# Four convolution layers on eight cores: offset convolutions and coefficients moved, the dense stage reordered, group statistics and one convolution from split operands, the first softmax moved forward

### Which function is being tuned?

```python
# layer 0: deformable bottleneck
h = relu(bn(conv1x1(x, w1)))                       # 1024 -> 256
off = conv3x3(h, w_off) + b_off                    # 18 offsets per pixel
h = relu(bn(einsum(bilinear_sample(h, off), w2)))  # 9 taps, 4 corners each
x = relu(bn(conv1x1(h, w3)) + x)                   # 256 -> 1024
# layer 1: dense bottleneck
h = relu(scale_bias(conv1x1(x, w1)))
h = relu(scale_bias(conv3x3(h, w2)))
x = relu(scale_bias(conv1x1(h, w3)) + x)
# layer 2: deformable bottleneck with a sigmoid mask and three group norms (32 groups)
h = relu(gn(conv1x1(x, w1)))
om = conv3x3(h, w_off) + b_off                     # 27 per pixel: 18 offsets, 9 masks
h = relu(gn(einsum(bilinear_sample(h, om) * sigmoid(mask), w2)))
x = relu(gn(conv1x1(h, w3)) + x)
# layer 3: local self-attention, 32 heads of 8 channels, 3x3 neighbourhood
h = relu(bn(conv1x1(x, w1)))
q, k, v = relu(bn(wq @ h)), relu(bn(wk @ h)), bn(wv @ h)
att = softmax(sum_over_head(q * (unfold3x3(k) + pos)), over 9 neighbours)
h = relu(bn(sum_over_9(unfold3x3(v) * att)))
x = relu(bn(conv1x1(h, w3)) + x)
```

### What does the change do?

Offset convolutions: six (layer 0) or seven (layer 2) of the eight are made before the loop, in their own banks, and the rest in the loop's first tile. The coefficients of batches 1 and 2 are cut into pieces of 1 to 4 chained steps, spread over the taps of the first tile and the start of the second.

```diff
-        def offset_banks(t):
-            return (6, 7) if t < 2 else (2, 3)
+        AHEAD = {"B0": 6, "B2": 7}
+        CONV_AT = {"B0": {1: 6, 3: 7}, "B2": {2: 7}}
+        PIECES = {"B0": ("place", "parts", "index", "corners"), "B2": ("place", "parts", "index", "sigmoid", "corners")}
...
             def before_loop(name, n):
 
+                turn_offsets(name, n, 0)
+                for t in range(2, AHEAD[name]):
+                    offset_conv(name, t)
                 pe.wait_ge(sem(name[0] + "_tev"), past(name, "tev") + NT)
-                turn_offsets(name, n, 0)
                 pe.wait_ge(sem(name[0] + "_of"), past(name, "of") + 1)
...
             def later_offsets(name, n, k):
 
-                if k < 6:
-                    split_plane(name, k + 2)
-                if k in (5, 8):
-                    batch = 1 if k == 5 else 2
-                    offsets_turned(name, n, batch)
-                    for part in range(2):
-                        coefficients(name, batch, part)
+                if k in CONV_AT[name]:
+                    split_plane(name, CONV_AT[name][k])
+
+            def later_coefficients(name, n, t, k):
+
+                for batch, piece in PIECE_AT[name].get((t, k), ()):
+                    if piece == "place":
+                        offsets_turned(name, n, batch)
+                    coefficients(name, batch, piece)
```

```diff
-        W_ORDER = [(0, 0), (1, 0), (0, 1), (1, 1)] + [(q, g) for q in range(2, len(WJ)) for g in range(WG)]
+        W_ORDER = [(q, g) for q0 in range(0, len(WJ), 2) for g in range(WG) for q in (q0, q0 + 1)]
+        W_ORDER[4:8] = [(q, g) for q in (2, 3) for g in range(WG)]
...
+        VR = 3
...
-            for n in range(1, W_UNITS):
+            for n in range(1, W_UNITS - 1):
                 winograd_unit(n)
```

```diff
                 for s in range(SUB):
+                    first, last = t == 0 and s == 0, t == NT - 1 and s == SUB - 1
+                    high = h2_high[u][:, s, :]
                     for c in range(KB):
-                        mm = pe.matmul(ps[:, 4 + c, 0:CB + 1 - c * P], h2t[u][:, s, c * P:(c + 1) * P],
-                                       h2t[u][:, s, c * P:CB + 1], start=(t == 0 and s == 0),
-                                       stop=(t == NT - 1 and s == SUB - 1))
+                        mm = pe.matmul(ps[:, 4 + c, c * P:CB + 2], high[:, c * P:(c + 1) * P], high[:, c * P:CB + 2],
+                                       start=first, stop=last)
+                    for c in range(KB):
+                        mm = pe.matmul(ps[:, 6 + c, 0:CB + 2], h2_low[u][:, s, c * P:(c + 1) * P], high,
+                                       start=first, stop=last)
                 mm.then_inc(sem("F_mm"), 1)
...
             def channel_moments():
                 pe.wait_ge(sem("F_g"), 1)
-                pe.transpose(ps[:, 6, 0:P], second[:, 0, P:CB], ident[:, :]).then_inc(sem("F_pe"), 1)
-                for m in range(KI):
+                for m in WINDOW_ORDER:
                     for c in range(KB):
-                        pe.matmul(ps[:, 7, 2 * m:2 * m + 2], w3s[:, c, m * P:(m + 1) * P], h2_means[:, c, :],
-                                  start=(c == 0), stop=(c == KB - 1))
...
+                        mm = pe.matmul(ps[:, m, 0:CB + 2], w3s[:, c, m * P:(m + 1) * P], moment[:, c, :],
+                                       start=(c == 0), stop=(c == KB - 1))
                     mm.then_inc(sem("F_pe"), 1)
```

```diff
-                        mm = pe.matmul(ps[:, 2 * (j % 2) + m, 0:CPX], w1s[:, k, m * P:(m + 1) * P],
-                                       xw[k][:, j * CPX:(j + 1) * CPX], start=(i == 0), stop=(i == KI - 1))
-                mm.then_inc(sem("T_c1"), 1)
+                        o = slice(m * P, (m + 1) * P)
+                        mm = product3(ps[:, 2 * j + m, 0:CPX], w1s_r[:, k, o], w1low_t[:, k, o], high, low,
+                                      i == 0, i == KI - 1)
+                    mm.then_inc(sem("D_c1"), 1)
+                    between(i)
...
-            for j in range(CHUNKS):
-                window_conv1(j)
-                if j:
-                    window_qkv(j - 1)
-            window_qkv(CHUNKS - 1)
+            window_conv1(0)
+            window_conv1(1)
+            window_qkv(0)
+            window_qkv(1)
+            window_conv1(2, first_logits)
+            window_qkv(2)
...
-            pipelined(first, step, drain, NTQ)
+            pipelined(lambda t, u: None, step, drain, NTQ)
```

More of the change, by code:

```diff
@@ L92 @@
           "C2": [n % 8 for n in range(UNITS)]
-          + [(*range(RING), 12, 13)[n % 8] for n in range(NSAMPLE - UNITS)]}
+          + [(4, 5, 12, 13, 0, 1, 2, 3)[n % 8] for n in range(NSAMPLE - UNITS)]}
 def place_counts():
@@ L401, in build @@
         GN_STEPS = 4
-        W3_STEPS = 3 * KI + 3 + 3
         def share_rows(t, dy):
@@ L1020, in turn_logits @@
                     tr.then_inc(sem("H_px"), 1)
-            def first(t, u):
-                for j in range(KB * TAPS):
-                    logits(t, u, j)
-                turn_logits(t)
             def first_groups(t):
@@ L1069, in step @@
                         tail3(t - 1, 4 + j // 3)
+                    if not more and 13 <= j < 13 + 4:
+                        first_half3(t, j - 13)
                 if prev:
@@ L1528, in exps @@
                     nc.scalar.activation(lg[:, s, :], lg[:, s, :], ACT.Exp).then_inc(sem("H_ex"), 1)
-            def first(t, u):
-                for i in range(3):
-                    keep_logits(t, i)
             def step(t, u, prev, more):
@@ L1617, in coefficients @@
                 tile = ds(t0 * UNITS, n)
-                count = [INDEX_STEPS * part]
+                done = PIECES[name][:PIECES[name].index(piece)]
+                count = [sum(LINKS[p] for p in done)]
                 def link(ins):
@@ L1995, in unit_out @@
                 elif j != 2:
-                    dve.wait_ge(sem("W_o"), 3 + g)
-                for m in range(KB):
+                    dve.wait_ge(sem("W_o"), 6 if g else 3)
+                for m in ms:
                     dve.wait_ge(sem("W_mm"), KB * n + m + 1)
@@ new lines, in summed @@
+                def summed(i):
+                    m = WINDOW_ORDER[2 * i]
+                    dve.wait_ge(sem("F_wm"), i + 1)
+                    nc.vector.tensor_reduce(gnt[:, 1, m:m + 2], weighed[i % 2], AX.X, ALU.add).then_inc(sem("F_sm"), 1)
+                window_split(0)
+                for i in range(KI // 2):
+                    m = WINDOW_ORDER[2 * i]
+                    dve.wait_ge(sem("F_pe"), 2 * i + 2)
+                    if i >= 2:
+                        dve.wait_ge(sem("F_sm"), i - 1)
+                    nc.vector.tensor_tensor(weighed[i % 2], ps[:, m:m + 2, 0:CB], w3t[:, m:m + 2, :], ALU.mult)\
+                        .then_inc(sem("F_wm"), 1)
+                    if i:
+                        summed(i - 1)
+                    if i == 0:
+                        window_split(1)
@@ L2247, in sums @@
                         .then_inc(sem("H_at"), 1)
-            def first(t, u):
-                for j in range(KB * TAPS):
-                    product(t, u, j)
             def residual3(t, u, m, last=False):
-                residual("H", t, u, own_blocks(t), (4, 5, 6, 3, 4, 5, 6, 3) if last else (4, 5, 6, 3, 3, 3, 3, 3), (m,))
+                residual("H", t, u, own_blocks(t), range(KI) if last else (4, 5, 6, 3, 3, 3, 3, 3), (m,))
             def step(t, u, prev, more):
@@ L2301, in _ @@
             shares_edges("B0")
+            for t in range(2, 4):
+                split_plane("B0", t)
             offsets_turned("B0", NOFF[0], 0)
-            for part in range(2):
-                coefficients("B0", 0, part)
+            for piece in PIECES["B0"]:
+                coefficients("B0", 0, piece)
+            for t in range(4, AHEAD["B0"]):
+                split_plane("B0", t)
             deformable(step0, drain0)
-            for n in range(1, W_UNITS):
-                nxt = n + 2
-                if nxt < W_UNITS:
-                    if nxt % WG == 0 and nxt > 4:
-                        weights_full(nxt // WG)
-                        weights_low(nxt // WG)
-                    input_full(nxt)
-                    input_low(nxt)
-                unit_out(n)
-                if n == 4:
-                    split_low()
+            input_full(3)
+            unit_out(1)
+            input_low(3)
+            input_full(4)
+            input_low(4)
+            input_full(5)
+            input_low(5)
+            unit_out(3)
+            weights_full(3)
+            input_full(6)
+            weights_low(3)
+            input_low(6)
+            input_full(7)
+            split_low()
+            input_low(7)
+            input_full(8)
+            weights_low(4)
+            input_low(8)
+            input_full(9)
+            unit_out(6, [0])
+            input_low(9)
+            unit_out(6, [1])
+            weights_low(5)
+            input_full(10)
```

(59 more changed lines are left out.)

711 lines of the change are left out of this document (456 added, 255 removed).

### What did one profiled run look like?

One profiled execution on the slowest core, in us unless ns is written; L12 is line 12 of the kernel. 1 busy time (PEld: TensorE's weight loads), 2 busy tenths in 40 slices (PEclk: granted clock), 3 DMA queues, 4 the chain that ended last, 5 costly groups with the idle time before them and its releaser, 6 DMA issues. The chain is left out here.

```text
span 1980.3 us, 19256 instructions; the slowest of 8 cores (1921.1 to 1980.3 us)
## 1 busy us (share of the span) xinstructions
PE 1611.3 (81%) x6009; PEld 1024.5 (52%) x6009; DVE 1243.2 (63%) x2701; ACT 857.9 (43%) x1535; POOL 716.7 (36%) x645
## 2 busy tenths in 40 slices
PE   7958788888888888988899839677576776699986
PEld 5745454454554454676688625433243333378643
DVE  5537666666675665676566427777676777563384
ACT  3534345344454443232677434344343444333234
POOL 0025544555555551000000025566656666400044
PEclk9989899999999899998999869899788898889988
DMA  8877799989999994202454587598898989700002
GB/s 247 268 236 252 228 336 284 314 284 311 300 299 304 302 309 142 85 0 85 148 192 170 194 259 232 197 314 277 272 314 278 318 283 311 264 1 22 0 1 85
DMA packets 157810, 431.67 MB, mean 218 GB/s; under 512 B 19586, under 2 KB 36611, under 8 KB 156557
## 3 DMA queue, kind: packets, MB, share of 16 engines
q0 software_dynamic: 84096, 306.75, 47.5%
q1 hardware_dynamic: 51935, 84.48, 14.0%
q10 hardware_dynamic: 21678, 39.22, 5.3%
HBM read 374.40 MB, written 55.99 MB: 217 GB/s over the span
## 5 line engine op out<-in xcount | busy, mean ns | idle before, releaser
L1790 DVE SCALAR_TENSOR_TENSOR arena<-arena,coefw 128x256 f32<-128x256 f32 x1302 | 532.0, 479 | 241.2 <-ACT arena L1274 156.9
L640 POOL DMA_INDIRECT arena<-tab,idxw x434 | 501.0, 1154 | 419.2 <-DVE arena L1790 258.2
L793 PE MATMUL ps<-arena,w2s 128*128 128x512 f32 x1152 | 563.1, 635 | 14.3 <-issue 9.0
L1274 ACT ACTIVATE arena<-arena,coefw 128x256 f32<-128x256 f32 x434 | 214.0, 507 | 418.8 <-DMA arena<-tab,idxw 306.8
L774 PE MATMUL ps<-ident,arena 128*128 128x128 f32 x1152 | 173.6, 299 | 245.7 <-DVE arena L1790 201.4
L793 PEld LDWEIGHTS ps<-arena,w2s 128*128 128x128 f32 x1152 | 226.5, 207 | 252.3 <-issue 249.5
L774 PEld LDWEIGHTS ps<-ident,arena 128*128 128x128 f32 x1152 | 142.9, 154 | 327.7 <-DVE arena L1790 199.7
L1259 ACT ACTIVATE arena<-ps 128x512 f32<-128x512 f32 x288 | 154.1, 586 | 87.8 <-PE ps L774 63.8
L683 POOL TENSOR_TENSOR gnt<-gnt,half 128x2 f32<-128x2 f32 (+1 forms) x3 | 3.1, 1029 | 438.7 <-DVE gnt L2186 438.7
L702 PE MATMUL ps<-spare_rounded,w3s_rounded 128*128 128x512 f32 x256 | 113.9, 445 | 9.1 <-issue 8.2
L1790 DVE SCALAR_TENSOR_TENSOR arena<-hq,coefw,arena 128x256 f32<-128x256 f32 x240 | 98.7, 479 | 35.9 <-ACT arena L1274 21.2
(11 more groups left out here) (334 smaller groups left out, 2549.1 us busy)
## 6 DMA issues: line engine op xcount, KB each, us to landing
xbuf<-in_x SPq DMA_DIRECT2D x36, 512.0 KB, 9.7
x<-xbuf ACTq DMA_DIRECT2D x32, 512.0 KB
xbuf<-x SPq DMA_DIRECT2D x8, 2048.0 KB
x<-xbuf ACTq DMA_DIRECT2D x8, 2048.0 KB
xbuf<-in_x SPq DMA_DIRECT2D x7, 2048.0 KB
tab<-hq SPq DMA_DIRECT2D x32, 256.0 KB, 5.6
tab<-arena SPq DMA_DIRECT2D x32, 256.0 KB, 4.2
arena<-tab,idxw POOLq DMA_INDIRECT x434
```

The source lines that it names most:

```text
L640: nc.gpsimd.indirect_dma_start(out=ring[place].rearrange("p a b -> p (a b)"), out_offset=None, in_=tab_rows, in_offset=bass.IndirectOffset ...
L793: mm = pe.matmul(ps[:, 4 + m, :], w2s[:, k, c, m * P:(m + 1) * P], sampT[:, (u * TAPS + k) % 2, c, :], start=(k == 0 and c == 0), stop=(k ...
L1274: mul = nc.scalar.activation(samp[:, (u * TAPS + k) % 2, s, :], ring[place][:, 0, :], ACT.Copy, scale=coefw[:, u, 0, s * TAPS + k:s * TAPS ...
L1790: step = nc.vector.scalar_tensor_tensor(dst, ring[PLACES[name][t * UNITS + n]][:, j, :], coefw[:, u, j, s * TAPS + k:s * TAPS + k + 1], ds ...
```

### How fast was the old version?

| what | before |
|---|---|
| time, median of 3 runs (lowest to highest) | 1977.51 us (1961.86 to 1992.2) |
| the profiled execution, its span (slowest core, core 3) | 1980.3 us |
| spans of the eight cores | 1921.1 to 1980.3 us |
| busy: PE / DVE / ACT / POOL | 1611.3 / 1243.2 / 857.9 / 716.7 us |
| mean granted TensorE clock, core 3 | 0.922 |
| DMA moved | 431.67 MB, mean 218 GB/s |

### What happened to the run time?

Faster: a run takes 6.5% less time than it did.

The changed kernel took 1844.73 us (median; 1840.7 to 1889.64 in 5 executions) against 1977.51 us: the ratio to the kernel before is 0.9348, 95% interval 0.9297 to 0.9399, a gain of 6.5%, or 133 us. Some executions of most kernels had the cores of a die at a lower granted clock and took longer; the ratios, the profiles shown, and the times given for the experiments leave them out. The profile of the changed kernel is that of one more execution of the same kernel, which took 1824.95 us where about 1840 us had been expected (1823.1 us from the first to the last instruction on its slowest core). So the changed kernel's own executions lie between 1825 and 1845 us, and a whole time can't show what a part of less than 20 us is worth; the parts are read from stretches of the traces.

The account below looks back on a forecast made before the run. The gather loops' middles were taken as DMA-bound (busy 0.99), with gains only where nothing is full: 18 + 12 + 15 + 12 + 20 + 4 = 81 us, so 1977 - 81 = 1896, given as 1900 us, range 1868 to 1942.

Parts of the forecast that it names:

- The first tiles: First tile of each gather loop: raising DMA share from 0.74 and 0.50 to 0.99 saves 12 and 24 us; half taken, 18.
- The dense stage: Dense stage: TensorE idle 11.8 of 50 us; 12 us saved for the whole stage, as VectorE stays busy there.
- Statistics: Statistics: one product with w3 replacing four dependent steps, masks off VectorE, 15 us; second moments about 6 more; 21 us.
- The window: First residual to first weighted sum: 26 us, from split products (6) and first logits and softmax under the window's matmuls (20).
- The split conv1x1: Window: rounded matmuls take a product from 0.63 to 0.51 us, so 48 of them save 6 us.
- The first logits and softmax: Before the first weighted sum: logits hold the chain 15.8 us, softmax follows; under the window's matmuls 20 us saved.
- The end: End of the kernel: 4 us saved.
- The rest of loop 1: Gathers of tiles 2 to 7: loop middles held by DMAs, busy 0.99, hardly touched by the change; 0 us.
- The rival: Gathers no earlier, dense units bound by VectorE, h2's window delays third norm: 30 us gain, 1947 us; within 2% chance 0.12.

### Why the prediction missed the time

The kernel gained 133 us where 81 were forecast (1844.7 against 1977.5 us; 1900 was given, with a lower bound of 1868). The main cause of the gain is that the gathers of each loop's first tiles no longer stand still behind offset convolutions and coefficients: the first two tiles of both gather loops went from 321 to 261 us, 60 us. In loop 1's first tile GpSimd waited 24.9 us for VectorE's combinations before it could issue gathers, and waits 9.5 us now. The second is the new order of the dense stage, which went from 348 to 317 us, 31 us. With the old places of convolutions and coefficients put back alone, 46 us of the 60 returned; with the old dense stage put back alone, 27 us of the 31.

- **The first tiles, 18 us forecast, 60 measured: the term that failed.** The mechanism was right, that convolutions and coefficients between the taps kept the DMAs idle. Its size was not: only one 50 us window per loop was priced, and then half of it was struck off "as the chains only move". Over whole tiles the DMA engines were busy 0.66 of 83 us and 0.67 of 88 us, with 0.85 of 64 us in the tile after in loop 2: 28 + 29 + 10 = 67 us free to win. The chains did not merely move. The convolutions went to where TensorE had been idle: in the first 10.3 us after loop 1's first gather it had run nothing, and in the first 12.6 us it is now busy for 11.65 us. The first gather comes at 136 us, as before. With the undivided coefficients alone put back 10 us returned, with the convolutions as well 46 us; with only a load for TensorE at the old places, somewhat more than the convolutions', and nothing for VectorE to split or wait on, 20 us.
- **The dense stage, 12 us forecast, 31 measured: the second mis-sized term.** Of the idle time only part was counted, as VectorE stays busy. But TensorE alone had 324 us of work in 348 us; VectorE was busy 211. TensorE lost its time in seven pauses (20.0 us), of which the changed kernel has one of 1.1 us left. The forecast also put the clock at nothing: the same products took 12.9 us less at a granted clock of 1.00 than at 0.97. With the old order, the old two buffer sets and the last unit at its old place put back, the stage took 344 us, and 9.4 of the 12.9 us returned.
- **Statistics, 21 us forecast, 14 measured.** Right in kind: 58.7 to 44.5 us on the median core. It was not taken apart by a run.
- **The window, 26 us forecast, 7 measured.** This step failed in the other direction. The split conv1x1 was put at 6 us and is worth 4 (with plain float32 products the stretch took 103.1 us instead of 98.9). The first logits and softmax were put at 20 us, as the logits held the chain for 15.8 us; of the stretch's gain 3 us are left for them. What held the chain was TensorE itself: 36 instructions, 0.44 us apart, and TensorE was busy for 18.05 us of the 19.8 us from the first logit to the first exponential. Under other products of TensorE such work is not hidden, it is added. TensorE had been idle for 7.6 of the window's 105.7 us, and is for 6.7 of 98.7 now.
- **The end, 4 us forecast, 6 measured.** From the last weighted accumulation to the end 25.0 us became 17.2; the stretch of the sums before it became 1.7 us longer.
- **The rest of loop 1, nothing forecast, 10 us measured** (440.5 to 430.4 us). The cores differ among themselves by 14 to 27 us there; no run gives this a cause.
- **The rival** (gathers start no earlier, the dense units stay bound by VectorE, the stored window of h2 delays the norm, 1947 us): the gathers indeed start no earlier, at 136 us, but that was never the condition of the gain; the other two did not happen.

What stays open: with the convolutions and coefficients put back, 14 of the 60 us of the first tiles did not return. The change also adds a wait between VectorE's combinations, which lets GpSimd's gather issues through sooner. With that wait left out as well, 5 more us returned, which is less than the cores differ among themselves; 9 us have no cause.

### What carries over to other kernels?

Price a disturbed stretch over its whole length, from event to event (first gather of a tile to first gather of the next), by the idle share of the resource that binds the undisturbed tiles, and strike nothing off unless a row shows where the work will be paid instead. Before counting a serial piece on the chain as time that overlap can hide, look at which engine is busy in it: if it is the one that is full in the stretch that the piece moves into, only that engine's idle time can be won. An engine that takes its work in order should meet no wait for another engine's side work between the steps that free a ring's buffers.

### What did the hardware show that was not expected?

A gather issued by GpSimd while VectorE combines (scalar_tensor_tensor of two float32 operands in SBUF) can be held, and not for one instruction: it is held until 0.81 us after the end of a whole gapless run, 2.40 us in all under a run of six and 7.15 us under one of 24, against 0.94 us. Most issues that start under such a run are not held, and no run shows what decides it. A wait of VectorE for its own last combination, which leaves it idle for 0.03 to 0.04 us between runs of six, cut issues over 1.5 us from 27 to 40 a core to 2 to 13. The Trainium skill, page "SBUF — State Buffer", section "Who interferes with whom", says that a VectorE instruction with two SBUF inputs contends with a GpSimd instruction that reads SBUF. The trace agrees with that for the held issues, with 7.15 us beside it, and adds that the end of a single instruction was not enough to let the other engine in; whether these issues read SBUF, the trace does not tell.

It cost little here: the changed kernel's first two tiles took 261 us with and without the gap.

TensorE's pauses cost more than their length here: in the dense stage 17.8 us less idle time came with 12.9 us less busy time for the same products, the granted clock going from 0.97 to 1.00. Not every pause did it. In the kernel before, on core 0, two windows of 10 us, at the two longest pauses (3.9 us until 895.4 us and 6.2 us until 947.4 us), read

```profile
895.00:905.00 10.00, 9.61 (x30) 7.67 (x31) 9.93 (x15) 0.34 (x1) 0.00 (x0) 0.68 0.00 1
...
945.00:955.00 10.00, 7.58 (x23) 6.03 (x24) 6.24 (x9) 8.58 (x14) 0.00 (x0) 0.66 0.07 27
```

The granted clock in them is 0.68 and 0.66 of full speed. Behind the pause of 1.2 us at 826 us and that of 2.8 us at 907 us it stayed at 1.00.
